# Expert merge of an FFN with the gates stationary and the raw weights moving in two column groups

### What is the reference?

```python
# B, S, D, F, E = 4, 1024, 256, 1024, 8
gh = relu(einsum('bsd,hd->bsh', x, gfc1_w) + gfc1_b)
g = (einsum('bsh,eh->bse', gh, gfc2_w) + gfc2_b).mean(axis=1)
W1m = W1 + einsum('be,efd->bfd', g, tv_W1)      # tv_W1: 8 x 1024 x 256, float32
b1m = b1 + g @ tv_b1
W2m = W2 + einsum('be,edf->bdf', g, tv_W2)      # tv_W2: 8 x 256 x 1024, float32
b2m = b2 + g @ tv_b2
h = relu(einsum('bsd,bfd->bsf', x, W1m) + b1m[:, None, :])
out = einsum('bsf,bdf->bsd', h, W2m) + b2m[:, None, :]
```

### What was edited?

The gates become the stationary operand (`gate_pick`, 128 rows by 64 columns: four images by 16 rows) and the raw weights move, 512 columns in a product. Two products with different columns of one weight block write the two halves of the 128 output partitions (`ps[64 * g:64 * g + 64]`), that is, two column groups of TensorE. ScalarE copies the result to SBUF, in its natural orientation, TensorE transposes it in four 128 x 128 pieces, and VectorE adds the base weights as before. Each of the 32 units runs its products two units ahead of its transposes. The blocks are of 16 rows of each expert, where they were of 32 rows of four experts.

With that go these changes. The ring has five buffers, the fifth of which is `w2_rows`; three loads are issued early rather than two, and the fourth and fifth once the base weights are transposed. A load of W2 is eight transfers, one for each expert. GpSimd reorders the base W2 and b1 (`turned`). The bias products stand ahead of the merge. W1 of image 0 is split between the additions of W2, and its normalized input is computed behind the merge.

```diff
-RING = 4
-EARLY = 2
+RING = 5
+EARLY = 3
+PARTS = 4 * FJ
+PART_BANKS = 4
+LOADS = [1] * FJ + [EXPERTS] * FJ
...
         w2_rows = sb("w2_rows", [P, CC, FF])
         w1_t = sb("w1_t", [P, CC, FF])
         w2_t = sb("w2_t", [P, FJ, C])
+        gate_pick = sb("gate_pick", [P, B, 16])
+        tv_slots = sb("tv_slots", [P, RING - 1, 8 * C])
+        tv_ring = [tv_slots[:, (i + 1) % (RING - 1), :] for i in range(RING - 1)] + [w2_rows[:].rearrange("p i f -> p (i f)")]
         b1_rows = sb("b1_rows", [EXPERTS + 1, FF])
         b2_rows = sb("b2_rows", [EXPERTS + 1, C])
         gates_wide = sb("gates_wide", [EXPERTS + 1, B, P])
-        gate_pick = sb("gate_pick", [P, 2, B, 32])
-        tv_ring = sb("tv_ring", [P, RING, 2, 4 * C])
+        merged_rows = w1_rows[:].rearrange("p j c -> p (j c)").rearrange("p (k n) -> p k n", n=512)
+        w2_raw = tv_slots[:, 0, :]
+        b1_raw = w1_rows[0:EXPERTS + 1].rearrange("p j c -> p (j c)")[:, FF:2 * FF]
...
-            sp.dma_start(w1_rows[:], w1.rearrange("(j p) c -> p j c", p=P)).then_inc(w_loaded, 16)
-            sp.dma_start(w2_rows[:], w2.rearrange("(i p) f -> p i f", p=P)).then_inc(w_loaded, 16)
-            sp.dma_start(b1_rows[0:EXPERTS, :], tv_b1).then_inc(w_loaded, 16)
-            sp.dma_start(b1_rows[EXPERTS:EXPERTS + 1, :], row(b1)).then_inc(w_loaded, 16)
-            sp.dma_start(b2_rows[0:EXPERTS, :], tv_b2).then_inc(w_loaded, 16)
-            sp.dma_start(b2_rows[EXPERTS:EXPERTS + 1, :], row(b2)).then_inc(w_loaded, 16)
-
-            tv1 = tv_w1.rearrange("e f c -> (e f) c").rearrange("(s p n i) c -> n p s (i c)", s=2, n=FJ, i=4)
-            tv2 = tv_w2.rearrange("e d f -> (e d) f").rearrange("(s p k) f -> k p s f", s=2, k=8)
+            sp.dma_start(w2_raw.rearrange("p (i f) -> p i f", f=FF), w2.rearrange("(i p) f -> p i f", p=P)).then_inc(w2_loaded, 16)
+            for q in range(8):
+                sp.dma_start(w1_rows[16 * q:16 * q + 16],
+                             w1.rearrange("(r n q) c -> q r n c", n=FJ, q=8)[q]).then_inc(w_loaded, 16)
+
+            tv1 = tv_w1.rearrange("e f c -> (e f) c").rearrange("(p n q) c -> n p (q c)", n=FJ, q=8)
+            tv2 = tv_w2.rearrange("e (n u r) f -> n e r u f", n=FJ, u=2)
             for n in range(2 * FJ):
+                if n == EARLY - 1:
+                    sp.wait_ge(qkv_ready, B * 2 * TILES)
                 if n == EARLY:
+                    sp.wait_ge(wt2_ready, 8)
+                    for rows, experts, base in ((b1_raw, tv_b1, b1), (b2_rows[:], tv_b2, b2)):
+                        sp.dma_start(rows[0:EXPERTS, :], experts).then_inc(bias_rows_loaded, 16)
+                        sp.dma_start(rows[EXPERTS:EXPERTS + 1, :], row(base)).then_inc(bias_rows_loaded, 16)
+                if n == RING:
                     keep_normalized(B - 1)
-                if n == EARLY:
-                    sp.wait_ge(gh_done, 4 * B + 4)
-                    sp.wait_ge(xn2_lo, 4 * B)
                 if n >= RING:
-                    sp.wait_ge(merge_ready, 2 * (n - RING) + 2)
+                    sp.wait_ge(part_ready, 2 * (n - RING) + 2)
                 if n == FJ:
                     for half in range(2):
                         sp.wait_ge(kept_hi[half], 16 * B + 16)
                     load_normalized(0, 0)
                 if n == FJ + 4:
                     load_normalized(0, 1)
-                src = tv1[n] if n < FJ else tv2[n - FJ]
-                sp.dma_start(tv_ring[:, n % RING], src).then_inc(tv_loaded[n % RING], 16)
+                slot, loaded = tv_ring[n % RING], tv_loaded[n % RING]
+                if n < FJ:
+                    sp.dma_start(slot, tv1[n]).then_inc(loaded, 16)
+                else:
+                    for e in range(EXPERTS):
+                        sp.dma_start(slot[16 * e:16 * e + 16, :].rearrange("p (u f) -> p u f", u=2),
+                                     tv2[n - FJ, e]).then_inc(loaded, 16)
...
+            def turned(dst, src):
+
+                return nc.gpsimd.tensor_copy(dst.rearrange("p (n q r) -> p n q r", q=8, r=16),
+                                      src.rearrange("p (r n q) -> p n q r", n=FJ, q=8))
...
+                else:
+                    pool.wait_ge(w2_loaded, 16)
+                    for i in range(CC):
+                        turned(w2_rows[:, i, :], w2_raw[:, i * FF:(i + 1) * FF]).then_inc(w2_turned, 1)
+                    pool.wait_ge(bias_rows_loaded, 16 * 4)
+                    turned(b1_rows[:], b1_raw).then_inc(b1_turned, 1)
...
+            act.wait_ge(b1_turned, 1)
+            for t in range(PARTS):
+                act.wait_ge(part_ready, t + 1)
+                if t >= PART_BANKS:
+                    act.wait_ge(merge_ready, t - PART_BANKS + 1)
+                dst, src = merged_rows[:, t % PART_BANKS, :], ps[:, t % PART_BANKS, :]
+                if t >= PARTS // 2:
+                    dst = dst.rearrange("p (k q r) -> p k q r", q=8, r=16)
+                    src = src.rearrange("p (r k q) -> p k q r", q=8, r=16)
+                nc.scalar.activation(dst, src, ACT.Copy).then_inc(part_copied, 1)
...
-            for s in range(2):
-                last = nc.vector.tensor_tensor(gate_pick[:, s], pick32[:].unsqueeze(1).broadcast_to([P, B, 32]),
-                                               ps[:, 1, B * s:B * s + B].unsqueeze(2).broadcast_to([P, B, 32]), ALU.mult)
-            last.then_inc(small_done, 1)
+            dve.wait_ge(pick_made, 1)
+            nc.vector.tensor_tensor(gate_pick[:], pick16[:].unsqueeze(1).broadcast_to([P, B, 16]),
+                                    ps[:, 1, 0:B].unsqueeze(2).broadcast_to([P, B, 16]), ALU.mult).then_inc(small_done, 1)
...
-            normalized_input(0, 0)
             for half in range(2):
                 dve.wait_ge(kept_hi[half], 16 * B + 16)
                 dve.wait_ge(kept_lo[half], 16 * B + 16)
 
-            for second in range(2):
-                with dve.Fori(0, 2) as q:
-                    for k in range(4):
-                        for g in range(2):
-                            dve.wait_ge(merge_ready, second * 16 + q * 8 + 2 * k + g + 1)
-                            src = ps[:, 2 * k + g, :].rearrange("p (i b r) -> p i b r", b=B, r=32)
-                            if not second:
-
-                                dst = w1_merged[:].rearrange("p c b (r q k i) -> p c q k i b r", q=2, k=4, i=4)[:, g, q, k]
-                                base = w1_t[:].rearrange("p c (r q k i) -> p c q k i r", q=2, k=4, i=4)[:, g, q, k]
-                            else:
-                                dst = w2_merged[:].rearrange("p j b (r q k) -> p q k j b r", q=2, k=4)[:, q, k, 4 * g:4 * g + 4]
-                                base = w2_t[:].rearrange("p j (r q k) -> p q k j r", q=2, k=4)[:, q, k, 4 * g:4 * g + 4]
-                            nc.vector.tensor_tensor(dst, src, base.unsqueeze(2).broadcast_to([P, 4, B, 32]),
-                                                    ALU.add).then_inc(bank_free, 1)
-                if not second:
-                    dve.wait_ge(bank_free, 8 + 16)
-                    for j in range(FJ):
-                        round_w1(0, j)
-                        residue_w1(0, j)
-            dve.wait_ge(bank_free, 8 + 32)
+            for t in range(PARTS):
+                n, u = t // 2 % FJ, t % 2
+                dve.wait_ge(merge_ready, t + 1)
+                src = ps[:, 4 + t % 4, :].rearrange("p (q b r) -> p q b r", b=B, r=16)
+                if t < PARTS // 2:
+
+                    dst = w1_merged[:, u, :, n * P:(n + 1) * P].rearrange("p b (q r) -> p q b r", r=16)
+                    base = w1_t[:, u, n * P:(n + 1) * P].rearrange("p (q r) -> p q r", r=16)
+                else:
+                    dst = w2_merged[:, :, :, n * 32 + u * 16:n * 32 + u * 16 + 16]
+                    base = w2_t[:, :, n * 32 + u * 16:n * 32 + u * 16 + 16]
+                nc.vector.tensor_tensor(dst, src, base.unsqueeze(2).broadcast_to([P, 8, B, 16]),
+                                        ALU.add).then_inc(bank_free, 1)
+                if t >= PARTS // 2 and t % 2:
+                    if t == PARTS // 2 + 1:
+                        dve.wait_ge(bank_free, PARTS // 2)
+                    j = (t - PARTS // 2) // 2
+                    round_w1(0, j)
+                    residue_w1(0, j)
+            dve.wait_ge(bank_free, PARTS)
...
+            normalized_input(0, 0)
...
-            for s in range(2):
-                last = mm(ps[:, 1, s * B:(s + 1) * B], expand8[:, 4 * s:4 * s + 4, :].rearrange("e f r -> e (f r)"),
-                          gates[0:EXPERTS, :], start=True, stop=True)
+            mm(ps[:, 1, 0:B], expand8[:].rearrange("e f r -> e (f r)"), gates[0:EXPERTS, :], start=True,
+               stop=True).then_inc(small_ready, 1)
+            pe.wait_ge(b1_turned, 1)
+            for j in range(FJ):
+                mm(ps[:, 4, j * B:(j + 1) * B], hidden_chunk(b1_rows[:], j), gates[:], start=True, stop=True)
```

(93 more changed lines are left out.)

### What did one profiled run look like?

How to read it: one execution, slowest core, us unless ns; L and a number is a source line. 1 busy time by engine, 2 the same in 40 slices (tenths; PEclk the granted TensorE clock), 3 DMA queues, 4 the chain that set the end, 5 groups by cost and what they waited for, 6 DMA issues and landing times.

```text
span 629.5 us, 10158 instructions
## 1 busy us (share of the span) xinstructions
PE 576.3 (92%) x3644; PEld 471.4 (75%) x3644; DVE 434.2 (69%) x1073; ACT 264.9 (42%) x486; POOL 110.6 (18%) x108
## 2 busy tenths in 40 slices
PE   4787999989999899997988689999999999999994
PEld 2444874868748687486866579998899999999994
DVE  3777666887668885788225636784749779778747
ACT  4166465355653557523653320001444444444441
POOL 4201400006000060000300000001715513522500
PEclk9589899999999999998998979998999999999998
DMA  5603100150000300003700077990010231132001
GB/s 175 225 2 93 58 1 2 68 207 10 0 0 0 128 23 1 0 2 133 271 2 1 1 268 241 348 344 4 1 68 15 87 100 54 46 100 97 4 33 68
DMA packets 20391, 51.58 MB, mean 82 GB/s; under 512 B 2652, under 2 KB 5375, under 8 KB 19336
## 3 DMA queue, kind: packets, MB, share of 16 engines
q1 hardware_dynamic: 19256, 50.94, 22.8%
q10 hardware_dynamic: 1104, 0.23, 0.2%
HBM read 37.53 MB, written 12.58 MB: 80 GB/s over the span
## 4 chain that ended last, share of the span: by engine, by line
PE 76%; DVE 9%; ACT 4%; issue 2%; DVEq 0%; POOL 0%; ACTq 0%
PE ps L1193 29%; PE ps L1494 14%; PE ps L1477 10%; PE ps L1436 4%; PE ps L1300 2%; PE ps L1183 2%; PE ps L1234 2%; PE ps L1221 2%; PE ps L1243 2%; PE ps L1411 1%; DVE q_t L734 1%; PE ps L1291 1%; PE ps L1368 1%; PE ps L1309 1%; DVE xn L734 1%
## 5 line engine op out<-in xcount | busy, mean ns | idle before, releaser
L1105 DVE TENSOR_TENSOR h_lo<-h_f,h_hi 128x512 fp32r<-128x512 f32 x64 | 47.8, 747 | 46.3 <-ACT h_f L619 46.2
L616 ACT ACTIVATE h_hi<-ps,b_now 128x512 fp32r<-128x512 f32 x64 | 44.0, 688 | 81.9 <-PE ps L1193 81.9
L1494 PE MATMUL ps<-w_hi,h_lo 128*128 128x256 f32 x256 | 72.6, 284 | 0.0
L1494 PE MATMUL ps<-w_lo,h_hi 128*128 128x256 f32 x256 | 72.5, 283 | 0.0
L1494 PE MATMUL ps<-w_hi,h_hi 128*128 128x256 f32 x256 | 72.3, 283 | 0.0
L441 POOL TENSOR_TENSOR xb<-xc,b_now 128x256 f32<-128x256 f32 x32 | 35.9, 1150 | 157.6 <-DVE xc L962 89.1
L1477 PE MATMUL ps<-gate_pick,tv_ring 128*128 128x128 f32 x512 | 59.8, 282 | 0.9 <-DVE idle L949 0.9
L1477 PEld LDWEIGHTS ps<-gate_pick,tv_ring 128*128 128x128 f32 x512 | 59.6, 199 | 0.9 <-DVE idle L949 0.9
L752 DVE TENSOR_REDUCE neg_halves<-ps 128x1 f32<-128x512 f32 x64 | 40.0, 684 | 24.5 <-PE ps L1221 24.4
L1193 PE MATMUL ps<-xc_hi,w_hi 128*128 128x512 f32 x128 | 52.0, 406 | 0.0
L1193 PE MATMUL ps<-xc_lo,w_hi 128*128 128x512 f32 x128 | 51.7, 404 | 0.0
(11 more groups left out here) (215 smaller groups left out, 1220.6 us busy)
## 6 DMA issues: line engine op xcount, KB each, us to landing
tv_ring<-in_L_ffn_tv_W_dram SPq DMA_DIRECT2D x16, 1024.0 KB, 7.2
xin<-in_x_dram SPq DMA_DIRECT2D x4, 1024.0 KB, 4.8
t<-in_x_dram SPq DMA_DIRECT2D x4, 1024.0 KB, 5.9
normal_t<-xn_hi SPq DMA_DIRECT2D x8, 512.0 KB, 3.8
normal_t<-xn_lo SPq DMA_DIRECT2D x8, 512.0 KB, 3.8
xc_hi<-normal_t SPq DMA_DIRECT2D x8, 512.0 KB, 4.7
xc_lo<-normal_t SPq DMA_DIRECT2D x8, 512.0 KB, 5.5
out_dram<-res SPq DMA_DIRECT2D x7, 512.0 KB, 3.5
```

The costliest lines, as they stand in the source:

```text
L616: nc.scalar.activation(h_hi[:, j, :], ps[:, j % 2, :], ACT.Relu, bias=b1_now[:, half, j:j + 1])
L1105: nc.vector.tensor_tensor(h_lo[:, j, :], h_f32[:, j % 2, :], h_hi[:, j, :].bitcast(F32), ALU.subtract).then_inc(h_split, 1)
L1494: last = mm(ps[:, 4 + 2 * half + i // 2, (i % 2) * C:(i % 2 + 1) * C], hs[:, j, tok], ws[:, j, :], start=(j == 0 and k == 0 and i % 2 == 0 ...
```

### How fast was the old version?

| | |
|---|---|
| Median of 3 runs | 631.63 us (627.68 to 634.34) |
| The profiled execution: its own time | 631.42 us |
| Its span in the profile | 629.5 us |
| Mean granted TensorE clock | 0.958 of full |
| TensorE busy | 576.3 us, 92% of the span |
| VectorE busy | 434.2 us, 69% |
| ScalarE busy | 264.9 us, 42% |
| GpSimd busy | 110.6 us, 18% |
| Chain of work that ended last | TensorE 76%, VectorE 9%, ScalarE 4% |
| First and last start of a merge product (L1477) | 373.3 and 432.8 us |

### What did the forecast say?

The prediction took TensorE to bound the merge: 59.8 us before, less 47.6 us after, less a 2 us wait, plus 0.9 us of idle time filled, a gain of about 11 us. It forecast 621 us, range 613 to 630.

### Did it help?

The edit cost 2.6% of the run time.

The changed kernel took 647.68 us (median of 4 runs, 641.87 to 649.66) against 631.08 us before: a ratio of 1.0263, 95% interval 1.0227 to 1.0299. It is slower by about 16.6 us; 621 us was forecast. Every ratio here leaves out slow runs, those more than 1.5% above the fastest of their kernel.

What follows compares the result with a forecast made beforehand.

Steps and rivals of the forecast that it cites:

- the thirteen loads behind the five early ones: Weight and normalized-input loads during the merge: at about 2.8 us per 1,024 KB they need about 37 us, less than the merge.
- The overlap of the column groups: Merge products on TensorE: two in different column groups overlap like the head dots, 0.95 us a pair, 30.4 us for 32.
- The rival that forecast 645 us: Merge pairs of 64 columns don't overlap, 0.9 us a product, 75 us with transposes; slower by over 1% had chance 0.09.
- The sizes of the merge: TensorE's merge: 30.4 us of product pairs plus 17.2 us of transposes, together 47.6 us, 1.49 us a unit.
- A transpose: TensorE's 128 transposes in the merge: 0.134 us each, 17.2 us in all.
- VectorE did not bind: VectorE's share per merge unit: 1.11 us in the first half, about 1.47 us in the second, nearly tying with TensorE.
- ScalarE's copy: ScalarE's new copy in each merge unit: near 0.60 us, fitting inside a unit.
- The bias products "only move": Bias products go from behind the merge to ahead of it, filling the 0.9 us TensorE idles at the start.
- The wait for VectorE behind the merge: After the merge TensorE waits for one addition and one split, about 2 us, which the bias products had covered.
- The sum: Net gain on TensorE's path: 59.8 - 47.6 - 2 + 0.9 = about 11 us, the FFN behind it unchanged.

### Why was the prediction wrong?

**The main cause of the loss.** The prediction put the transfers at 2.8 us for each 1,024 KB, from a stretch of the kernel before at 374 GB/s, and concluded that the thirteen loads behind the five early ones would need 37 us and hide behind the merge. This step failed. The rate was taken from transfers over 128 partitions and used for others: a W2 block now comes as eight transfers of 128 KB into sixteen neighbouring partitions each. In the changed kernel the DMA engines are as busy as ever there, a share of 1.04 to 1.06, and move 186 to 191 GB/s between 400 and 420 us; the loads, the first of them issued at 385.4 us, last until 448 us, 63 us instead of 37 (40 us in the run with wide transfers, told below). TensorE waits 13.2 us for them, and some units behind a wait run at half clock: after waits of 2.3 and 5.5 us two products take 1.98 and 1.97 us instead of 1.08, both at a granted clock of 0.50.

With each W2 block in one transfer over 128 partitions, which brings other rows of the tensor and leaves the rest of the kernel as it is, the rate was 405 to 416 GB/s, the waits were gone, and the kernel took 624.68 us instead of 647.68, which is 0.9915 of the kernel before (0.9892 to 0.9938). So the W2 loads cost about 23 us by the medians. By the profiles 19.3 us of it lie in the merge: the 13.2 us of waits, and most of the rest in the units at low clock. Without them the change gains about 5 us; a kernel that has both the wide loads and the right W2 was not run.

**Why such a transfer is slow.** Eight transfers of 128 KB over all 128 partitions took 627.95 us (one run), so number and size are not the main cause. With the same source, the same packets and every eighth partition as the target, the stretch from the first merge product to the FFN fell from 75.3 to 67.6 us, and the median 4 KB packet of the loads from 0.34 us to 0.31 us where the engines were full and to 0.19 us where they weren't. In the kernel before, over 128 partitions and with the engines at 0.98, a packet of that size took 0.16 us. So where the bytes land matters, by one profiled run of each.

With every eighth partition the order of the transfers counts too: in the order 0, 4, 1, 5, 2, 6, 3, 7 a transfer landed after 2.9 us instead of 4.2, and between 420 and 430 us the median packet took 0.18 us instead of 0.31. With the neighbouring partitions as the target the same order changed little in its one profile (75.2 us, 177 GB/s), while its four runs spread from 634.83 to 646.97 us. What makes these targets slow, no run here shows, nor how many transfers were at work at once. With every eighth partition SyncE needed 0.63 us for each issue, 207 GB/s, which hid any higher rate of the W2 loads.

**The overlap of the column groups: right.** The prediction took four overlapping head dots as the model and 0.95 us for a pair of products. In the trace a unit's two products take 1.01 us until the next operation, and no kernel here showed the products in series. The rival that forecast 645 us for that reason got near the measured time by a mechanism that did not occur (and its own terms, 75 us in place of 47.6, give 648 us).

**The sizes of the merge.** A transpose was put at 0.134 us and measured 0.146 us (0.585 us for four); with the products a unit takes 1.595 us, not 1.49, which is 3.4 us over 32. The first three units' products took 5.4 us, at a granted clock of 0.50 (381.7 to 387.1 us), where they take 3.2 us at full clock, 2.2 us more; that was left out. VectorE did not bind, as forecast, and ScalarE's copy took 0.597 us against 0.60.

**The bias products "only move".** They took 4.1 us behind the merge, at a granted clock of 0.91, and 7.1 us ahead of it, at 0.50, 3 us more. With W2 in one transfer and the bias products back behind the merge, the kernel took 623.36 us against 624.68, intervals overlapping. By its profile the stretch from the gates to the FFN was 3.3 us shorter and the FFN 0.7 us longer. In time about 1.6 us is seen by the ratios, which these runs can't tell from nothing. The wait for VectorE behind the merge was 2.6 us, not 2.

**The sum.** The prediction's terms came to a gain of 11 us. In the profile of the kernel with one transfer, the stretch from the gates to the FFN was 64.1 us against 66.2 before: of the 11 us, 3.4 went to the unit, 2.2 to the first units' clock, 3 to the bias products and 0.6 to the wait, which leaves 1.8; 2.1 was measured. With W2 in wide transfers the time, 624.68 us, lies in the stated range of 613 to 630 us, so these smaller misses alone would not have left it.

### What carries over to other kernels?

Before a load's rate is carried from one kernel to the next, compare the target partitions of one transfer. Here the same DMA share, 0.98 to 1.06, went with 374 GB/s, 405 GB/s and 191 GB/s, so a GB/s figure held for its layout only, and a share near 1 said nothing about the bytes. Cutting a block by expert or head along the partitions makes every piece narrow; prefer pieces that each span all 128 partitions, and few of them, as each issue of a 128 KB piece cost 0.46 to 0.63 us of the queue's time here. A design that leaves a merge no slack against its loads should be summed with the loads' own rate first.

### What did the runs show of the hardware?

- Transfers of 128 KB into sixteen neighbouring partitions: 186 to 191 GB/s at a share of 1.04 to 1.06, and 0.36 us for the median 4 KB packet there; transfers of 1,024 KB over 128 partitions: 405 to 416 GB/s at 1.00 to 1.02. The 4 KB packets of the kernel before, over 128 partitions, took 0.16 us.
- The issue of a transfer took longer for targets that step by eight partitions (0.63 us, eight in 5.04 us) than for neighbours (0.46 us, eight in 3.7 us), by the shortest groups of eight. For 1 KB in each of 128 partitions it took 0.47 us (eight in 3.75 us) to 0.58 us (sixteen in 9.33 us).
- VectorE's additions from PSUM took 1,125 ns each before and 691 ns after, for the same 512 elements: they now write and read runs of sixteen neighbouring elements, where they had written to W1 and W2 with a stride of eight or more elements. No run isolates this; in both kernels VectorE waited for TensorE between them (19.3 and 54.6 us).
- A transpose of 128 x 128 in float32 took 0.146 us here (0.585 us for four) and left one record, 128 for 128; a float32 product left two, 128 for 64.
